# The order of the SBUF tiles in a four-stage transformer kernel: the small tiles placed ahead of x and of x1

## What was changed

Sixteen small tiles are asked for earlier. Twelve of them now stand ahead of `x_in`, and four ahead of `x1`. With the rounding to 32 bytes (a tile of 48 bytes takes 64), the twelve take 416 bytes of each partition, and the four 160. So the tiles from `x_in` up to `inv`, among them `xT`, `q` (the queries), `kT`, `vx`, `ctxT` and `prob`, lie 416 bytes further on than before. `x1` and the tiles from `yT` to `y_x3` lie 576 bytes further on. The weights ahead of `x_in` stay where they are.

In the kernel before, every large tile starts at a multiple of 64 bytes. `xT` and `q` start at multiples of 256, and `yT` at an odd multiple of 64. After the change the tiles from `x_in` to `inv` start 32 bytes beyond a multiple of 64, and `yT` starts at a multiple of 128. No instruction is added or taken away.

```diff
         bo_tg, bo1_tg = sb("bo_tg", [P, D]), sb("bo1_tg", [P, D])
 
+        ident_r, ident_y = sb("ident_r", [P, NPAIR], F32R), sb("ident_y", [P, KD * HR1], F32R)
+        own_head, own_row = sb("own_head", [P, HPM]), sb("own_row", [P, HR1])
+        tg = sb("tg", [P, 4])
+        gate_b_s = sb("gate_b_s", [NE, 1])
+        bqkv1_s = sb("bqkv1_s", [P, 3, KD])
+        neg_half, eps = sb("neg_half", [P, TT]), sb("eps", [P, T])
+        x_st6, x_mv, x_rstd = sb("x_st6", [P, T, 6]), sb("x_mv", [P, T, 2]), sb("x_rstd", [P, 2, T])
         x_in = sb("x_in", [P, T, D])
         x_res = sb("x_res", [P, T, D])
         xT = pair("xT", [P, KD, S])
...
         an, inv = sb("an", [P, 4, S]), sb("inv", [P, 2, S])
+        half = sb("half", [P, 2])
+        y_st6, y_mv, y_rstd = sb("y_st6", [P, T, 6]), sb("y_mv", [P, T, 2]), sb("y_rstd", [P, 2, T])
         x1 = sb("x1", [P, T, D])
 
         yT = pair("yT", [P, KD, S])
...
         y_x3 = sb("y_x3", [P, T, D])
-        ident_r, ident_y = sb("ident_r", [P, NPAIR], F32R), sb("ident_y", [P, KD * HR1], F32R)
-        own_head, own_row = sb("own_head", [P, HPM]), sb("own_row", [P, HR1])
-        tg = sb("tg", [P, 4])
-        gate_b_s = sb("gate_b_s", [NE, 1])
-        bqkv1_s = sb("bqkv1_s", [P, 3, KD])
-        neg_half, eps, minus_one = sb("neg_half", [P, TT]), sb("eps", [P, T]), sb("minus_one", [P, T])
-        x_st6, x_mv, x_rstd = sb("x_st6", [P, T, 6]), sb("x_mv", [P, T, 2]), sb("x_rstd", [P, 2, T])
-        y_st6, y_mv, y_rstd = sb("y_st6", [P, T, 6]), sb("y_mv", [P, T, 2]), sb("y_rstd", [P, 2, T])
+        minus_one = sb("minus_one", [P, T])
         y_minus = sb("y_minus", [P, T])
-        half = sb("half", [P, 2])
         lg_n = sb("lg_n", [P, 4, T])
```

## What the kernel has to compute

```python
x = x + tanh(g_xattn[0]) * L0_xattn(layernorm(x), ctx)     # 16 heads of 64, 120 context rows
x = x + tanh(g_ffn[0])   * L0_ffn(layernorm(x))            # dense mixture of 8 experts 256x256
x = x + tanh(g_xattn[1]) * L1_xattn(layernorm(x), ctx, ctx)  # 16 heads of 16, with biases
x = x + tanh(g_ffn[1])   * L1_ffn(layernorm(x))            # 2 of 8 experts, first 512 tokens
```

## The kernel as it stood

| what | value |
|---|---|
| time, median of 3 | 3699.72 us |
| the profiled execution's own time | 3701.58 us |
| its span in the profile | 3699.8 us |
| mean granted TensorE clock | 0.995 of full speed |
| TensorE matmul busy | 3653.1 us, 99% |
| VectorE busy | 2379.0 us, 64% |
| ScalarE busy | 1675.2 us, 45% |
| GpSimd busy | 1522.5 us, 41% |
| DMA traffic, mean | 18 GB/s |

### Its profile

The page is one execution under the profiler, slowest core; times in us unless marked ns, Lnnn a source line. Parts: engine busy times, 40 slices in busy tenths (PEclk is TensorE's granted clock), DMA queues, the critical chain, the costliest instruction groups (busy, mean ns, idle before and its releaser), DMA issues.

```text
span 3699.8 us, 96766 instructions
## 1 busy us (share of the span) xinstructions
PE 3653.1 (99%) x34836; PEld 3003.3 (81%) x34836; DVE 2379.0 (64%) x5438; ACT 1675.2 (45%) x3115; POOL 1522.5 (41%) x1718
## 2 busy tenths in 40 slices
PE   7999999999999999999999999999999999999998
PEld 5888888888888888888888888888888888888865
DVE  4666666666666666666666666666666666666675
ACT  4444444444444444444444444444444444444431
POOL 3334434434434434434434434434434434434433
PEclk8999999999999999999999999999999999999999
DMA  3000000000000000000000000000000000000001
GB/s 98 11 14 17 12 12 17 12 12 17 12 12 17 12 12 17 12 12 17 12 12 17 12 12 17 12 14 16 12 15 14 12 15 14 12 16 14 13 32 59
DMA packets 58923, 64.91 MB, mean 18 GB/s; under 512 B 5345, under 2 KB 55809, under 8 KB 58241
## 3 DMA queue, kind: packets, MB, share of 16 engines
q1 hardware_dynamic: 57389, 62.93, 5.4%
q10 hardware_dynamic: 1491, 1.40, 0.1%
HBM read 47.01 MB, written 17.30 MB: 17 GB/s over the span
## 4 chain that ended last, share of the span: by engine, by line
issue 62%; POOL 24%; PE 9%; POOLq 3%; DVE 1%; ACT 0%; SPq 0%; DMA 0%; DVEq 0%; ACTq 0%
POOL q_lo L639 6%; POOL q_lo L644 4%; PE g L873 3%; POOL xn L583 3%; PE g L867 3%; POOL kmx L632 2%; POOLq L581 2%; POOL y_x L615 2%; POOL x_res L595 2%; POOL kbd_hi L623 2%; POOL x_rstd L578 1%; PE scores L867 1%; POOL y_rstd L574 1%; POOLq L188 0%; PE scores L970 0%
## 5 line engine op out<-in xcount | busy, mean ns | idle before, releaser
L810 ACT ACTIVATE prob<-scores 120x1024 f32<-120x1024 f32 x512 | 497.0, 1020 | 160.8 <-PE scores L1008 119.8
L1357 DVE SCALAR_TENSOR_TENSOR x<-g,lg_w,x 128x256 f32<-128x256 f32 x1024 | 483.1, 482 | 59.6 <-PE g L867 31.1
L1296 DVE TENSOR_REDUCE x_nm<-g 128x4 f32<-128x480 f32 x512 | 307.0, 652 | 195.5 <-PE g L936 195.4
L710 ACT CAST q_hi<-g 128x512 fp32r<-128x512 f32 x256 | 149.9, 586 | 593.3 <-PE g L867 593.3
L867 PE MATMUL g<-ew_hi,yT_hi 128*128 128x512 f32 x1024 | 416.0, 406 | 0.0
L644 POOL TENSOR_TENSOR q_lo<-an,q_hi 128x512 fp32r<-128x512 f32 x256 | 328.9, 1295 | 204.9 <-ACT q_hi L839 204.9
L867 PE MATMUL g<-ew_lo,yT_hi 128*128 128x512 f32 x1024 | 401.9, 392 | 0.0
L867 PE MATMUL g<-ew_hi,yT_lo 128*128 128x512 f32 x1024 | 398.9, 390 | 0.0
L1296 DVE TENSOR_REDUCE y_nm<-g 128x4 f32<-128x480 f32 x512 | 301.0, 650 | 143.4 <-PE g L947 143.3
L1261 DVE TENSOR_TENSOR an<-g,inv 128x512 f32<-128x512 f32 x256 | 170.9, 689 | 296.6 <-ACT inv L829 188.6
L639 POOL TENSOR_TENSOR q_lo<-q_full,q_hi 128x512 fp32r<-128x512 f32 x256 | 325.5, 1283 | 10.7 <-ACT q_full L744 10.4
(11 more groups left out here) (215 smaller groups left out, 9447.7 us busy)
## 6 DMA issues: line engine op xcount, KB each, us to landing
out<-y_x SPq DMA_DIRECT2D x64, 256.0 KB, 2.2
x_in<-in_x SPq DMA_DIRECT2D x61, 256.0 KB, 2.7
ctx_in<-in_ctx SPq DMA_DIRECT2D x123, 120.0 KB, 2.0
wk_s<-in_gu SPq DMA_DIRECT2D x8, 512.0 KB, 3.8
vx<-in_ew SPq DMA_DIRECT2D x2, 1024.0 KB, 5.1
wk_s<-in_wk SPq DMA_DIRECT2D x1, 1024.0 KB, 5.1
prob<-in_wq SPq DMA_DIRECT2D x1, 1024.0 KB, 7.9
wv_s<-in_wv SPq DMA_DIRECT2D x1, 1024.0 KB, 10.3
```

The costliest lines, as they stand in the source:

```text
L710: a.copy(dst, ring.bank(job)[:, 0:cols]).then_inc(done.sem, 1)
L810: a.activation(prob[:, e].rearrange("p o u s -> p (o u s)"), scores[0:NK, banks, :].rearrange("p o c -> p (o c)"), ACT.Exp, scale=scale).t ...
L1296: ring.has_emptied(v.tensor_reduce(heads, ring.bank(job[1])[:, 0:4 * NK].rearrange("p (h n) -> p h n", h=4), AX_X, ALU.max, negate=True), ...
L1357: ins = v.scalar_tensor_tensor(out=x1[:, t, :], in0=ring.bank(Y_FFN[j])[:, o * D:(o + 1) * D], scalar=lg_w[:, t, 2 * n + o:2 * n + o + 1], ...
```

## Measured

The kernel needs nearly the same time, 0.25% less.

The changed kernel takes 3689.24 us (median of 13 runs, 3686.05 to 3694.18); beside it the kernel before takes 3699.72 us (median of 13 runs, 3695.84 to 3702.0). The ratio is 0.9975, with a 95% interval from 0.9968 to 0.9983. So the change makes the kernel faster by 0.25%, or 6 to 12 us of 3700. The profiled execution of the changed kernel has a span of 3692.5 us against 3699.8 us. It was the longest of its 13 runs (3694.18 us), so the spans differ by 7.3 us where the medians differ by 10.5.

The account below looks back on a forecast made before the run. The prediction took TensorE to bound the kernel, busy 3653.1 of 3699.8 us. With no instruction added or removed and no alignment cost expected, the terms summed to zero: 3700 us, with a range of 3670 to 3735 us.

Parts of the forecast that it names:

- the distance between matmul starts: On TensorE: near 0.12 us for 256 columns and 0.23 us for 512, some 0.01 us of each instruction being no streaming.
- the effect of the new places: Moved operands of TensorE's matmuls: no change in read rate, sum zero, 3700 us; chance 0.45 for within 0.2%.
- four score steps: Score matmuls on `kT` pairs: 0.47 us with an odd pair, 0.48 us with an even one, so 32 bytes off costs nothing.
- Nothing from yT: Expert products: moving `yT`, stationary there, was expected to change nothing.
- The way to the slower side: Streamed operands 32 bytes off: one more 64-byte step, 0.007 us per read, some 49 us, about 3749 us; chance of slower 0.27.
- The way to the faster side: Projections, output products, experts: other distances may avoid reads meeting in memory; 23 us less, 3677 us; chance of faster 0.28.

## Looking back

### Why the prediction was wrong

The main cause of the gain: a stream of float32r products, each with a new stationary operand, has a rate that depends on the distance of the stationary and the streamed operand in SBUF, modulo 256 bytes. The change moves `yT` from 192 to 0 bytes from the expert weights, and `xT` and `q` from 128 to 32 bytes from theirs. In a kernel that holds nothing but these streams the expert product goes from 229.0 to 226.7 ns and the query product from 118.6 to 117.9 ns at just these distances, and in the kernel one turn of the loop, that is one sequence, goes from 55.380 to 55.259 us, 7.7 us in 64 turns. The changed kernel took 3689.24 us and the kernel before 3699.72 us. The forecast was no change, 3700 us; the measured time lies inside the stated range of 3670 to 3735 us, on the side that was given a chance of 0.28.

**What bounds the kernel.** The prediction took TensorE as the limit and the distance between matmul starts as the measure. That was right: its busy time fell by 6.9 us and the span by 7.3 us, and from 600 to 3100 us TensorE was idle for at most 0.02 us in any 500, before and after.

**The step that failed.** The prediction put the effect of the new places at zero. It read from the trace that every second `kT` pair starts 32 bytes off a multiple of 64, found 0.47 and 0.48 us for four score steps, and concluded that such an offset costs nothing, for a stationary operand and then for streamed ones as well. Two things are wrong with it. The rows are rounded to 0.01 us, and the effect is 0.7 ns for a query product and 2.4 ns for an expert product, so that two such rows can't exclude it (over 56 turns the same four steps take 473.4 and 475.0 ns). And it asked for the wrong quantity: the alignment of one tile to 64 bytes. With all weights and all places moved on by 64 bytes together, the rates went with them unchanged, so the place of one tile by itself did nothing; a common move by 32 bytes was not run. Where the tile was moved against the weights, distances of 0, 64, 128 and 192 bytes, all aligned, gave 226.7, 233.4, 232.5 and 229.0 ns.

**"Nothing from yT."** The prediction expected nothing from `yT` because it is stationary in the expert products. Its place had the largest effect of those measured: with it 96 bytes off the weights, where the twelve small tiles ahead of `x_in` alone or the four ahead of `x1` alone put it, the kernel took 3708.42 us and 3713.43 us, both slower than the 3699.99 us of the kernel before beside them, and the changed kernel, with it at distance 0, 3689.24 us. That it was moved with the x tiles matters too: with only `yT` and its neighbours moved to distance 0 the kernel took 3695.83 us, with only the x tiles moved against the weights 3695.85 us, beside 3697.52 us of the kernel before.

**The way to the slower side.** It was one more step of 64 bytes for each streamed read that starts 32 bytes off, 49 us in all. The queries' streamed `xT` starts 32 bytes off a multiple of 64 after the change, and its 48 products take 59 ns per turn less, where that step would have cost 48 times 7 ns more. That mechanism isn't there.

**The way to the faster side.** Named as a rival was that two reads meet in the memory and that other distances between the tiles and the weights may avoid it, with 23 us. The part on the distances is what happened, at 7.7 us by the turns, and the term was mis-sized; that the reads meet in the memory was not shown. The term took a quarter of 10 ns for each of 144 products, a quarter without a row behind it. Measured are 46, 59 and 23 ns per turn for the 48 products of experts, queries and outputs, 0.9 ns per product on average and not 2.5.

**What stays open.** By the rates of the streams alone the change would give -114 ns per turn for the experts, -35 for the queries and -12 for the outputs, and the kernel shows -46, -59 and -23. In the kernel a run of products has to settle into its rate: after the change the 226.7 ns set in with the sixth product of the run of 36, and the run of 12 behind the transposes never settles at them and takes 2.862 us where it took 2.844 before. In the kernel of streams alone they stand from the first product at distance 0. Moving x alone and y alone gave 55 and 22 ns per turn and both together 121; nearly all of the missing 44 is in the expert products, whose run starts behind products of moved tiles. That their start depends on where those tiles lie fits this, but no run takes it apart. What in the memory or in TensorE's reads makes the period of 256 bytes was not shown.

### What to carry to other kernels

Where TensorE is busy without a gap and works in float32r with a new stationary operand for each product, the place of a tile against the weights it meets is worth a look. Measure the rate at the eight distances of 32 bytes in a kernel that holds nothing but the stream; here it told the time of two new layouts to 1 us, starting from the turn of the kernel before, while for the change itself it would have told 161 ns per turn for the three groups where 128 came. New small tiles ahead of such operands gave 0.25% here and cost 0.23% and 0.36%, so a change that also shifts tiles should be compared with the tiles held in place. Differences of 2 ns per instruction are read from the starts over a whole run of products, never from two rows of a timeline.

### What the runs showed of the hardware

- Products of 512 streamed columns in float32r start 226.7 to 234.2 ns apart, by the distance of the operands modulo 256 bytes; with 256 columns it is 117.3 to 119.9 ns. Which distance is best differs: 0 is the best for the 512 columns (226.7 ns) and the worst for the 256 (119.8 and 119.9).
- The direction of the distance counts. Counted as stationary minus streamed, with 256 columns, 160 bytes gave 119.8 ns in both roles of the tile, and 96 bytes, the same distance the other way round, 118.7 and 117.3 ns.
- The Trainium skill, "TensorE: Matmul & The Clock Gate", "Back-to-back issue gap", has N/2.4 + 2.5 ns as the gap of an isolated product, 216 ns for 512 columns. The float32r stream here stays above that at every place, with 226.7 ns at the best. The same section has about 131 ns as the sustained distance of matmuls with 512 columns, each behind its weight load; the float32r streams here took 226.7 ns or more, and for them the measurement decides.
- The Trainium skill, "SBUF — State Buffer", "A bandwidth-pool intuition that's wrong (but worth ruling out)", lists a second, independent read port for the weight load. Two reads without influence on each other are not what the runs here show: the same streams take up to 7.5 ns more per product when only the distance between the two operands changes (226.7 to 234.2 ns).
- VectorE, busy for 295.87 of 350 us on PSUM and SBUF, changed the rate by no more than 0.02 ns per product, and plain float32 products (429 ns with 512 columns) did not depend on the distance.
